# Local attention in another slot order, with scores on quarters of the array and the clamp on GpSimd

## The diff under test

The clamp of the sums of squares moves from DVE to GpSimd. The scores of a pair of heads go as 64 x 64 weights on quarters of the array: head `a` of window `w` reads rows `64a` and writes partitions `64 (a ^ w)`, so in the second window the two heads change places, and the weighted values pick them up there. The queries are copied once, whole, to `q_turned`; `q_diag` and its zeros are gone. In each stream the steps of a slot stand in another order: ACT takes value, query and key copies first, then the exponential, squares ahead of raw copies; DVE takes maximum, sum of squares, scaling by `rn`, subtraction, its half of the rotation, normalisation, and the rotation's sum; PE scores after the weighted values. The projection of queries and keys runs two tiles ahead. At the end of a layer the first batch is centred in pC rather than pB, one slot earlier, and the first layer's gates and recurrences are spread otherwise.

```diff
 # GpSimd
+pool.wait_ge(s("ss_done"), g + 1)
+pool.tensor_scalar(ss[:, g % 2, :], ss[:, g % 2, :], 1e-24, None, ALU.max).then_inc(s("ss_clamped"), 1)
 pool.wait_ge(s("ss_clamped"), g + 1)
...
 # ScalarE
-for a in range(2):
-    h = slice(64 * a, 64 * a + 64)
-    act.activation(
-        q_diag[h, c % 2, :, :, a, :].rearrange("p v r q -> p r v q"),
-        pB[h, 0, :].rearrange("p (r v q) -> p r v q", r=PAIRS, v=WINS), ACT.Copy)
+act.activation(q_turned[:, c % 2, :, :].rearrange("p r q -> p (r q)"), pB[:, 0, :], ACT.Copy)
...
 # VectorE, in the new order (waits left out)
+dve.tensor_reduce(mx[:, (c - 1) % 2, :], ...)                # maximum of tile c - 1
+dve.tensor_reduce(ss[:, g % 2, :], sq..., AX.X, ALU.add)     # squares of tile g = c + 1
-dve.tensor_scalar(ss[:, g % 2, :], ss[:, g % 2, :], 1e-24, None, ALU.max).then_inc(s("ss_clamped"), 1)
+dve.tensor_tensor(qk_heads, qk_heads, rn[:, c % 2, :]..., ALU.mult)   # tile c
+dve.tensor_tensor(prob[:, (c - 1) % 2, :]..., ALU.subtract)
+dve.tensor_tensor(ropeB[:, v]..., swapped, table..., ALU.mult)        # twice, tile g
+dve.reciprocal(rs, o_ps[:, :, :, DH])                        # tile e = c - 2
+dve.tensor_tensor(o_tok[:, e % 2, w, :, :], ...)             # twice
+dve.tensor_tensor(qk[:, g % 2, :], ropeA, ropeB, ALU.add)
...
 # TensorE, scores
-for w in range(WINS):
-    for r in range(PAIRS):
-        keys = kT[:, c % 2, r, 0, :] if w else kT[:, c % 2, r, :, 0:WIN]
-        mm = pe.matmul(dst, q_diag[:, c % 2, w, r, :, :].rearrange("p a q -> p (a q)"),
-                       keys, start=False, stop=(r == PAIRS - 1))
+for r in range(PAIRS):
+    for w in range(WINS):
+        for a in range(2):
+            rows, out_rows = slice(64 * a, 64 * a + 64), slice(64 * (a ^ w), 64 * (a ^ w) + 64)
+            keys = kT[rows, c % 2, r, 0, :] if w else kT[rows, c % 2, r, :, 0:WIN]
+            to = pC[out_rows, w, r * P:(r + 1) * P]
+            mm = pe.matmul(to, q_turned[rows, c % 2, r, WIN * w:WIN * w + WIN], keys,
+                           start=False, stop=(r == PAIRS - 1))
...
 # TensorE, order of a slot
-# qkT(c), oT, v, mask and scores(c), pT, qk(one ahead), weighted values
+# v(c), qk(c + 2), qkT(c), weighted values(c - 2), mask and scores(c), oT(c - 2), pT(c - 1)
...
 # end of a layer
-pe.matmul(pB[:, 0, :], centre_sb[:, :], xs[:, b, 0:SEQ], ...)
+pe.matmul((pB if b else pC)[:, 0, :], centre_sb[:, :], xs[:, b, 0:SEQ], ...)
```

More of the change, by code:

```diff
@@ L146, in network @@
         c_w = xnT[:, 0:WROW]
-        q_diag = take(2 * 1024).rearrange("p (s v r a q) -> p s v r a q", s=2, v=WINS, r=PAIRS, a=2)
+        q_turned = take(2 * 512).rearrange("p (s r q) -> p s r q", s=2, r=PAIRS)
         kT = take(2 * 1024).rearrange("p (s r a k) -> p s r a k", s=2, r=PAIRS, a=2)
@@ L588, in gelu, with centred_copies, probabilities @@
                                    bias=b1e_sb[0:m, l, 1, j:j + 1]).then_inc(s("gelu_done"), 1)
[L590 to L594, removed]
+                def centred_copies(b):
+                    c = l * BATCH + b
+                    src = (pB if b else pC)[:, 0, :]
+                    act.wait_ge(s("cen_ps"), c + 1)
+                    if c >= 1:
+                        act.wait_ge(s("var_ps"), c)
+                    if c >= 2:
+                        act.wait_ge(s("h_done"), c - 1)
+                    act.activation(sq_cen, src, ACT.Square).then_inc(s("sq_cen_done"), 1)
+                    act.activation(d_cen[:, c % 2, :], src, ACT.Copy).then_inc(s("cen_copied"), 1)
+                def probabilities(e):
+                    act.wait_ge(s("subbed"), e + 1)
+                    act.activation(prob[:, e % 2, :], prob[:, e % 2, :], ACT.Exp).then_inc(s("exped"), 1)
+                for i in range(-2, NT + 2):
+                    c = base + i
+                    if 0 <= i < NT:
+                        act.wait_ge(s("v_ps"), c + 1)
+                        if c == 0:
+                            act.wait_ge(s("zeroed"), 5)
+                        if c >= 3:
+                            act.wait_ge(s("o_ps"), c - 2)
+                        v_ps = pE[:, 0, :].rearrange("p (h d) -> p h d", h=HEADS)
+                        act.activation(vw1[:, c % 4, :, 0:DH], v_ps, ACT.Copy)
+                        act.activation(vw0[0:WIN, c % 4, :, 0:DH], v_ps[0:WIN], ACT.Copy)
+                        act.activation(vw0[WIN:P, (c + 1) % 4, :, 0:DH], v_ps[WIN:P], ACT.Copy).then_inc(s("v_copied"), 1)
                         act.wait_ge(s("qkT_ps"), c + 1)
@@ L610, in _ @@
                         act.activation(kT[:, (c + 1) % 2, :, 1, 0:WIN], k_ps[:, :, WIN:P], ACT.Copy).then_inc(s("k_kept"), 1)
[L611 to L618, removed]
+                    if 1 <= i <= NT and c != 1:
+                        probabilities(c - 1)
+                    if i + 2 < NT:
+                        q = c + 2
+                        act.wait_ge(s("qk_ps"), q + 1)
+                        if q >= 1:
+                            act.wait_ge(s("ss_done"), q)
+                        act.activation(sq, pA[:, :, :].rearrange("p a n -> p (a n)"), ACT.Square).then_inc(s("squared"), 1)
+                        if q >= 2:
+                            act.wait_ge(s("ropeA_done"), 2 * (q - 1))
+                            act.wait_ge(s("ropeB_done"), 2 * (q - 1))
+                        act.activation(raw[:, q % 2, :], pA[:, :, :].rearrange("p a n -> p (a n)"), ACT.Copy).then_inc(s("raw_done"), 1)
+                    if c == -1:
+                        gate(0, 0)
+                        gate(0, 1)
+                        normalised_channels(1)
+                        gate(1, 0)
+                        gate(1, 1)
+                    if c == 0:
+                        normalised_channels(2)
+                        gate(2, 0)
+                        normalised_channels(3)
+                        gate(2, 1)
+                    if c == 1:
+                        gate(3, 0)
+                        gate(3, 1)
+                        probabilities(0)
+                    if i >= 2:
+                        e = c - 2
+                        t = i - 2
                         act.wait_ge(s("oT_ps"), e + 1)
@@ L622, in _ @@
                             pE[:, 1, :].rearrange("p (v k q) -> p v k q", v=WINS, k=4), ACT.Copy).then_inc(s("oT_copied"), 1)
[L623 to L641, removed]
+                    if 1 <= i <= NT:
+                        e = c - 1
                         act.wait_ge(s("pT_ps"), e + 1)
@@ L645, in _ @@
                         act.activation(pT, pB[:, :, :].rearrange("p a n -> p (a n)"), ACT.Copy).then_inc(s("pT_copied"), 1)
[L646 to L668, removed]
+                    if i == NT:
+                        centred_copies(0)
+                        if l == 0:
+                            decays()
                 for b in range(BATCH + 1):
@@ L677, in _ @@
                         gelu(c - 1, 1)
[L678 to L685, removed]
+                    if 1 <= b < BATCH:
+                        centred_copies(b)
                     if c == 0:
@@ L814, in _ @@
             first_normalised(0, 4)
-            dve.wait_ge(s("zeroed"), 1)
+            dve.wait_ge(s("zeroed"), 2)
             dve.wait_ge(s("xnT_ps"), 1)
@@ L957, in add_attn, with plus_epsilon @@
                         dve.tensor_tensor(xs[p, b, v], pA[p, c % 2, :], xs[p, b, v], ALU.add).then_inc(s("attn_added"), 1)
+                def plus_epsilon(b):
+                    c = l * BATCH + b
+                    dve.wait_ge(s("var_ps"), c + 1)
+                    if c >= 2:
+                        dve.wait_ge(s("rst_done"), c - 1)
+                    dve.tensor_scalar(var4[:, c % 2, :], pB[:, 1, 0:4], EPS, None, ALU.add).then_inc(s("var_done"), 1)
                 def hidden_product(c, j):
@@ L968, in hidden_product @@
                                              gel[0:m, n % 2, :], ALU.add, ALU.mult).then_inc(s("hid_done"), 1)
-                for st in range(NT + 2):
-                    g = base + st
-                    if g == 4:
+                for i in range(-1, NT + 2):
+                    c = base + i
+                    g = c + 1
+                    pos = (i + 1) % TPB
+                    if c == 3:
                         dve.wait_ge(s("consts"), CONSTS)
                         scale_w1(0)
-                    if st < NT:
+                    if 1 <= i <= NT:
+                        dve.wait_ge(s("scored"), c)
+                        dve.tensor_reduce(mx[:, (c - 1) % 2, :], pC[:, :, :].rearrange("p v (r k) -> p (v r) k", r=PAIRS),
+                                          AX.X, ALU.max).then_inc(s("max_done"), 1)
+                    if i + 1 < NT:
                         dve.wait_ge(s("squared"), g + 1)
@@ L979, in _ @@
                             dve.wait_ge(s("rn_done"), g - 1)
-                        dve.tensor_reduce(ss[:, g % 2, :], sq.rearrange("p (h d) -> p h d", d=DH), AX.X, ALU.add).then_inc(s("ss_done"), 1)
```

(196 more changed lines are left out.)

75 lines of the change are left out of this document (6 added, 69 removed).

## What the kernel has to compute

```python
q = l2norm(q) * qs                     # t / max(norm(t), 1e-12), per head of 64
k = l2norm(k) * ksc
q, k = rotary_xpos(q, k)
# windows of 64 queries; keys and values of the own and of the previous window
sim = jnp.einsum('bhwid,bhwjd->bhwij', bq, bk)
sim = jnp.where(mask, -jnp.finfo(sim.dtype).max, sim)
attn = jax.nn.softmax(sim, axis=-1)
out = jnp.einsum('bhwij,bhwjd->bhwid', attn, bv)
x = x + out @ wo                       # then a layer norm and a gated feed-forward, x = x + ...
```

## Baseline

| | before |
|---|---|
| median of three executions | 727.01 us (726.51 to 728.92) |
| the profiled execution: its own time | 727.22 us |
| its span on the core | 725.5 us |
| busy over the span: PE, DVE, ACT, POOL | 89%, 77%, 61%, 46% |
| busy in a steady slot, 100.65 to 109.40 us: PE, PEld, DVE, ACT, POOL | 8.72, 6.10, 8.48, 8.00, 5.79 us |
| granted PE clock in that slot | 1.00 |
| GpSimd's power of -0.5, each (32 of them) | 3275 ns |
| GpSimd's half of the rotation, each instruction (64) | 1309 ns |
| DVE's 128x1024 operations, each | 1.21 to 1.24 us |

### Profiler output for the unedited kernel

One profiled execution on the slowest core, in us unless ns is written; L12 is line 12 of the kernel. 1 busy time (PEld: TensorE's weight loads), 2 busy tenths in 40 slices (PEclk: granted clock), 3 DMA queues, 4 the chain that ended last, 5 costly groups with the idle time before them and its releaser, 6 DMA issues. The chain is left out here.

```text
span 725.5 us, 12405 instructions
## 1 busy us (share of the span) xinstructions
PE 645.3 (89%) x4649; PEld 368.6 (51%) x4649; DVE 560.5 (77%) x881; ACT 442.5 (61%) x740; POOL 334.9 (46%) x295
## 2 busy tenths in 40 slices
PE   4879999997799959999998889886987999999986
PEld 2446667775444436767766544443432444444332
DVE  6859999995764478999998427888789899876722
ACT  4678999995622258999998232443344555556762
POOL 6647766660012076666665043341115666652341
PEclk9999999999799999999999999999895899999999
DMA  5400000000010000000000000132230000000010
GB/s 165 133 1 1 2 1 1 1 2 1 0 44 0 0 1 1 1 2 1 1 1 3 1 0 1 43 95 65 60 90 2 1 2 3 3 1 3 2 47 15
DMA packets 17047, 14.52 MB, mean 20 GB/s; under 512 B 6066, under 2 KB 15068, under 8 KB 16988
## 3 DMA queue, kind: packets, MB, share of 16 engines
q1 hardware_dynamic: 16988, 13.73, 6.6%
HBM read 6.19 MB, written 1.05 MB: 10 GB/s over the span
## 5 line engine op out<-in xcount | busy, mean ns | idle before, releaser
L405 POOL TENSOR_TENSOR arena<-arena 128x512 f32<-128x512 f32 x64 | 82.3, 1309 | 103.9 <-ACT arena L653 57.7
L414 POOL TENSOR_TENSOR rn<-ss,mhalf 128x16 f32<-128x16 f32 x32 | 104.8, 3275 | 7.6 <-DVE ss L982 4.5
L746 ACT ACTIVATE arena<-pB 128x512 f32<-128x512 f32 x156 | 75.6, 527 | 40.4 <-PE pB L1598 40.0
L485 POOL TENSOR_SCALAR_AFFINE_SELECT arena<-arena 128x256 f32<-128x256 f32 (+1 forms) x96 | 46.3, 506 | 90.9 <-ACT arena L746 78.6
L1457 PEld LDWEIGHTS pC<-arena 128*128 128x128 f32 x512 | 59.7, 192 | 18.0 <-ACT arena L606 18.0
L1457 PE MATMUL pC<-arena 128*128 128x128 f32 x512 | 65.6, 281 | 3.3 <-ACT arena L606 3.2
L1174 DVE TENSOR_REDUCE nm<-pA 128x2 f32<-128x1024 f32 (+1 forms) x64 | 51.0, 816 | 7.2 <-PE pA L1578 7.0
L1009 DVE TENSOR_REDUCE mx<-pC 128x8 f32<-128x1024 f32 x32 | 39.1, 1223 | 19.7 <-PE pC L1457 19.7
L427 POOL TENSOR_TENSOR rst<-var,mhalf 128x4 f32<-128x4 f32 x8 | 8.1, 1010 | 99.2 <-DVE var L1083 99.2
L1618 PE MATMUL pE<-arena 128*9 128x256 f32 (+2 forms) x640 | 50.4, 393 | 3.6 <-DVE xs L1199 3.0
L602 ACT ACTIVATE arena<-pB 64x512 f32<-64x512 f32 x64 | 37.9, 592 | 22.3 <-PE pB L1408 21.9
(11 more groups left out here) (229 smaller groups left out, 1497.2 us busy)
## 6 DMA issues: line engine op xcount, KB each, us to landing
arena<-arena SPq DMA_DIRECT2D x48, 128.0 KB, 2.4
arena<-wqkv SPq DMA_DIRECT2D x2, 768.0 KB, 4.4
x_tok<-x SPq DMA_DIRECT2D x4, 256.0 KB, 5.4
out<-lru_out SPq DMA_DIRECT2D x4, 256.0 KB, 2.4
arena<-w SPq DMA_DIRECT2D x2, 341.0 KB
rope_sb<-rope SPq DMA_DIRECT2D x1, 512.0 KB, 6.0
arena<-wo SPq DMA_DIRECT2D x2, 256.0 KB
arena<-w SPq DMA_DIRECT2D x4, 64.0 KB
```

Source lines behind the costliest of these rows:

```text
L405: pool.tensor_tensor(ropeA[:, v].rearrange("p (h d) -> p h d", h=HEADS), raw[:, g % 2, v].rearrange("p (h d) -> p h d", h=HEADS), table[:, ...
L414: pool.tensor_tensor(rn[:, g % 2, :], ss[:, g % 2, :], mhalf[:, :], ALU.pow).then_inc(s("rn_done"), 1)
L485: pool.affine_select(v, v, [[0, v.shape[1]], [1, P]], ALU.is_ge, zero, base=0, channel_multiplier=-1).then_inc(s("e_masked"), 1)
L746: act.activation(slot[:, a, lo:hi], pB[:, a, 0:hi - lo], ACT.Exp).then_inc(s("e_done"), 1)
```

## On the chip

The edit saved 3.3% of the run time.

The changed kernel takes 703.98 us (median of four, 700.99 to 706.38) where the kernel before took 727.96 us in the runs beside it. The ratio is 0.967, 95% interval 0.965 to 0.970: 24 us less, close to the 706 us forecast.

What follows compares the result with a forecast made beforehand. The prediction took DVE's own work to bound the steady 8.75 us slot of local attention. From 727 us it took 15 us for 32 slots and 6 us for the layer ends: 706 us, between 696 and 721 us 8 times in 10.

Steps and rivals of the forecast that it cites:

- DVE sets the pace and waits for neither: Steady local attention: DVE, almost never idle, sets the 8.75 us slot; ScalarE (8.0 us) and TensorE follow closely.
- The clamp, forecast at 0.4 us a slot: Steady slot: moving it off DVE saves its 0.31 us, and an independent successor to the sum another 0.1 us.
- The order, forecast at 0.1 us: DVE's steady slot: parting maximum from subtraction and the rotation's product from its sum saves perhaps 0.1 us more.
- The quarters overlap as forecast: TensorE's weighted values: matmuls on quarters of the array should overlap as halves do, taking 1 to 1.9 us.
- the forecast way to a slower kernel: Quarters run one after another, about 3.9 us; slot 10.4 us, time near 780 us; chance of slower overall 0.10.
- would just fit: New ring from scaled queries to maximum: scores of 2.05 us fit beside about 4.7 us of other DVE work.
- has room: GpSimd in a steady slot: with about 5.8 us of work it can take the clamp on.
- The 6 us at the layer ends: Layer ends, DVE's 4.22 us wait: earlier output projection and centring, fewer trailing steps save 3 us a layer.
- the 0.45 to 0.5 us forecast: Steady slot of local attention: falls this much, to about 8.2 to 8.3 us; over 32 slots some 15 us.

## Looking back

### Why the total was forecast well and its parts were not

The main cause is the shorter steady slot of local attention, 8.75 us before and 7.80 us after: from the first layer's third maximum on, the slots of the two layers take 28 us less, while the whole span falls by 22.9 us. The new slot is DVE's own work without a wait. It needed all three parts of the change together: the scores as 64 x 64 matmuls on quarters of the array (with one whole query copy), the clamp on GpSimd, and the new order. Times of the kernels, with the steady slot of each:

| quarters | clamp on GpSimd | new order | time | slot |
|---|---|---|---|---|
| no | no | no | 727 us | 8.75 us |
| no | yes | no | 729.8 us | 8.74 us |
| yes | no | no | 718.1 us | 8.46 us |
| yes | yes | no | 715.1 us | 8.36 us |
| yes | no | yes | 732.1 us | 9.05 us |
| no | yes | yes | 755.8 us | 9.70 us |
| yes | yes | yes | 704.0 us | 7.80 us |

Where the 0.95 us of a slot went, by DVE's steps from start to start:

| DVE step, us | before | quarters | quarters and clamp | changed kernel |
|---|---|---|---|---|
| maximum | 1.26 | 1.25 | 1.25 | 1.13 |
| subtraction | 1.14 | 1.14 | 1.14 | 1.13 |
| scaling | 1.29 | 1.14 | 1.13 | 1.13 |
| reciprocal, normalisation | 0.91 | 0.90 | 0.91 | 0.91 |
| sum of squares | 1.24 | 1.24 | 1.13 | 1.13 |
| clamp | 0.31 | 0.25 | 0 | 0 |
| DVE's half of the rotation | 1.40 | 1.40 | 1.65 | 1.23 |
| its sum | 1.20 | 1.14 | 1.14 | 1.14 |

- **"DVE sets the pace and waits for neither" (TensorE nor ScalarE) was half right.** Before, a ring was as long as DVE's slot: scaling of queries and keys (ends at 105.46 us), their transposes, ScalarE's copies, the scores (108.51 to 110.56 us), the maximum (110.60 us), subtraction, next scaling. No step of it has slack; each starts within 0.06 us of the end of the one it needs:

```profile
105.52 1.09 PE L1408 MATMUL pB<-identf,arena 128*128 128x128 f32 x8
106.65 1.20 ACT L602 ACTIVATE arena<-pB 64x512 f32<-64x512 f32 x2 [0.26 <-PE pB L1408]
107.86 0.60 ACT L606 ACTIVATE arena<-pB 128x512 f32<-128x512 f32 x1
```

  DVE waited 0.06 us for the scores and 0.15 us for the weighted values that TensorE does behind them, hidden in steps of 1.20 and 1.29 us where 1.14 are possible, too short to show as idle time. Two limits of one length mean that shortening either gives little. The quarters took the scores from 2.05 to 1.04 us and one copy of about 0.6 us from the ring; alone they were worth 9 us.
- **The clamp, forecast at 0.4 us a slot and so the largest term, gave nothing by itself.** With the clamp moved and nothing else, the kernel took 729.8 us, ratio 1.004; with it left out altogether, 727.8 us. The ring stayed at 8.75 us, and DVE reached its half of the rotation while GpSimd's half still ran, and lost 0.31 and 0.34 us there. On top of the quarters the move gave 0.10 us a slot, 3 us. In the new order it is worth 28 us (732.1 to 704.0), because there the clamp on DVE would stand beside GpSimd's rotation and take 1.2 us.
- **The order, forecast at 0.1 us, gave 0.56 us on top of the other two (8.36 to 7.80).** Other work between maximum and subtraction gave 0.12 us; between rotation and its sum, with the rotation now clear of GpSimd's, 0.42 us. Of the 0.42 us, 0.25 are the collision with GpSimd's rotation (1.65 against 1.40 us), 0.17 come on top (1.40 to 1.23 us). So the term was mis-sized in both halves: parting an operation from its reader gave 0.29 us rather than 0.1, and the collision was not foreseen: in the kernel before, it shows in a steady slot only as a clamp of 0.39 us that takes 0.17 us elsewhere. In time the step gave 11 us, not 32 times 0.56 us = 18: only 22 of the 30 steps from maximum to maximum have the steady length, and the first two slots of the first layer take 4.3 us more than with the quarters and the clamp alone.
- **The quarters overlap as forecast** (1.04 us, inside the 1 to 1.9), so the forecast way to a slower kernel did not come. That whole scores of 2.05 us, as before, "would just fit" the new order was wrong: with whole scores and the clamp moved, the new order took 755.8 us. DVE waited 0.72 us a slot for the scores, and the scaling fell beside GpSimd's rotation and took 2.31 us.
- **GpSimd "has room" was barely true.** Its two rotation instructions grew from 2.51 to 3.54 us, since in the new order they, not DVE, lose the collision with the scaling. It is busy 7.44 of 7.80 us.
- **The 6 us at the layer ends came, but not from where they were expected.** They were forecast from an output projection and a centring that start a slot earlier. The last slot of each layer fell from 8.7 to 5.9 us: in the first layer DVE's wait of 4.22 us for the last scores is now 0.25 us, and one of 1.14 us for weighted values is new. From the last maximum to the last addition of the first layer's feed-forward both kernels take 77.6 us: centring earlier shows no gain there.
- **Losses elsewhere made the errors cancel, so the close total is partly luck.** A slot fell by 0.95 us, twice the 0.45 to 0.5 us forecast. Up to the first maximum the kernel gained 1.6 us, twelve slots of the first layer gained 10.2 us, its last slot 2.9 us, the second layer's slots 15.1 us. The first two slots of the first layer lost 3.3 us, the way from the first layer's feed-forward to the second's first maximum 1.0 us, the rest of the program behind the second layer's maxima 2.4 us. In the second slot DVE waits 7.84 us once for weighted values; PE had been idle for 3.15 us while ScalarE loaded a table and took its exponential, and the next eight transposes took 1.97 instead of 1.04 us, at a granted clock of 0.69 on average between 46 and 57 us (a mix of the 1.2 and 2.4 GHz levels; 1.00 in the kernel before in the same stretch). No run took this stretch apart, and its cause stays open.

### What to carry to other kernels

An engine without idle time need not be the only limit: follow the ring of steps that comes back to it, look for a step with slack, and compare steps from start to start with the shortest that the same operation shows elsewhere. Where two limits tie, parts that give nothing or even cost time alone can pay together, so judge them together and then take one out at a time. Before moving an operation in time, see which instruction of GpSimd will run beside it.

### What the runs showed of the hardware

- DVE and GpSimd's half of the rotation block one another for whole instructions. DVE's scaling of 128x1024 (both inputs in SBUF) took 1.21 us clear of GpSimd's rotation and 2.31 us when it started just behind the start of a rotation instruction of about 1.27 us; where the scaling started first, the two rotation instructions took 3.54 instead of 2.5 us. In the changed kernel the scaling starts at 102.58 us and GpSimd's second instruction at 102.61 us, so 0.03 us decide who loses. The Trainium skill, page "SBUF — State Buffer", section "Who interferes with whom", states that a DVE instruction with two SBUF inputs contends with a GpSimd instruction that reads SBUF, and that issue order decides; these rows agree. GpSimd's power of -0.5 also reads SBUF, yet DVE's sum of the rotation, with two SBUF inputs, ran wholly inside its span at the usual 1.23 us in the kernel before; these rows don't show that pair blocking:

```profile
108.16 3.28 POOL L414 TENSOR_TENSOR rn<-ss,mhalf 128x16 f32<-128x16 f32 x1
...
109.40 1.23 DVE L1002 TENSOR_TENSOR arena<-arena 128x1024 f32<-128x1024 f32 x1
```

- A clamp of 16 elements a partition took 1.22 us on DVE when it started 0.07 us into an instruction of GpSimd's rotation, with the quarters and the new order, and 0.17 us clear of GpSimd's rotation, in the kernel before at 263.77 us. The 0.39 us of the earlier trace rows are not clear of it: that rotation ran to 108.06 us, the clamp to 108.08 us. The Trainium skill, page "SBUF — State Buffer", section "Who interferes with whom", counts `tensor_scalar` among the operations that can take the shared ports; this agrees, and size did not protect it.

```profile
105.55 2.51 POOL L405 TENSOR_TENSOR arena<-arena 128x512 f32<-128x512 f32 x2 [2.85 <-ACT arena L653]
...
263.77 0.17 DVE L982 TENSOR_SCALAR ss<-ss 128x16 f32<-128x16 f32 x1
```

- An operation of DVE whose input is the result of the one just ahead of it started about 0.12 us later than an independent one: 1.25 us (with the quarters alone) against 1.13 us (changed kernel) for the step from the maximum to the next operation, 1.24 against 1.13 us for that from the sum of squares.
